# A pair-interaction tower: chunk 1 in two halves only for its first 16 tiles, later gathers spread over more steps

## The chip, the cores and the metric

The kernel runs on one core of a Trainium2 chip. The metric is device time in microseconds, from the first to the last instruction of the core and what the launch adds around it; lower is better. Engines are named as the profile names them: PE is the matrix engine (PEld its weight loads), DVE the vector engine, ACT the scalar engine, POOL the engine that issues the table gathers, SP the queue that issues the weight loads.

## The reference

For 2048 samples, 40 embedding rows of 64 numbers are looked up, one from each of 40 tables. Each of the 780 pairs of fields has its own 64x64 matrix, and gives one number per sample: row i times the matrix, times row j. These 780 numbers and 16 dense ones go through a small network.

```python
e = jnp.stack([tbl_0[ids[:, 0]], ..., tbl_39[ids[:, 39]]], axis=1)
viW = jnp.einsum('bpd,pde->bpe', e[:, i_idx], W)
z = jnp.einsum('bpe,bpe->bp', viW, e[:, j_idx])
h = jnp.concatenate([z, dense_ctx], axis=1)
h = jnp.maximum(h @ W_top1 + b_top1, 0.0)
h = jnp.maximum(h @ W_top2 + b_top2, 0.0)
y = h @ W_top3
```

## The kernel before

**Tiles, chunks and steps.** The 40 fields are 20 tiles of two fields. The 2048 samples are 4 chunks of 512, each of 4 blocks of 128 samples. A chunk is 196 steps, each one PSUM buffer of 1024 columns that PE fills and DVE multiplies (PE L1168 and L1182, DVE L1035 and L1066): 124 column steps (a column is four pairs of fields) and 72 row steps (a tile against the first 8 fields, for one block). A step's multiply on DVE raises the semaphore `prod_ready`; "product n" below is the n-th multiply, counted over all chunks from 1, and step n is the one with number n counted from 0, so that chunk 2 begins at step 196, chunk 3 at 392 and chunk 4 at 588.

**What follows a multiply.** The products of a column step are summed by PE against a band of ones (`sum_step`, L1196), two whole columns at a time. Those of a row step are summed by ACT (16 instructions with accumulation, L926), by DVE itself (L1076) or, from step 275 on, by POOL (six levels of halving, L834). ACT has three buffers for rows (`ROW_RING`): the multiply of a fourth waits until the first has been summed.

**Gathers and transposes.** POOL looks up the rows: one indirect DMA per field and block (L812), so 4 per tile for two blocks and 8 for four. The tiles 4 to 19 land in a ring of four buffers (`GRING`). PE transposes a pair of tiles (L1111), and ACT copies the result into `emb` (L880). PE, DVE and ACT each follow one written list, `ORDER`, in which a transpose stands at a step that `make_transpose_steps` works out ahead; a transpose whose gather has not landed holds up all that follows it on PE. POOL follows `POOL_ORDER`, its own list; each gather there first waits for the product whose number `issue_step` gives.

**When a gather may go.** `issue_step` takes the smaller of two: `steady`, a start and a number of steps per field (`FIRST_PART` and `FIRST_STEPS` for the second half of chunk 1, `CHUNK_STEPS` for the chunks 2 to 4), and `in_time`, which is 14 steps ahead of where the tiles are needed, with the four fields of a pair of tiles spread between the need of the pair before and their own.

**Chunk 1.** It runs in two parts of 256 samples, 98 steps each, so that work can begin with half of the gathers. A column step there is a "two": two columns with 256 samples each. The first part's gathers wait for no product. Its tiles 2 and 3 are not gathered but made by matmuls.

**The rest of a chunk.** During chunk c+1, four "top" visits of PE run the network of chunk c (L1226 to L1265); the first stands at step 21 of the chunk, right behind the transposes of tiles 10 and 11. SP loads weights (L770, 256 KB per four columns, a ring of 7) and row weights (L775, 256 KB per tile, a ring of 3), in the order of their last uses.

Of the kernel before, what the change touches and what calls it, by code (L numbers as in the profile page):

```python
# [10 lines left out]
CB = 512  # L11
CHUNKS = BATCH // CB
SUB = CB // P
# [167 lines left out]
PARTS = 2  # L181


def make_whole():
# [12 lines left out]
def make_first():  # L197

    steps = []
# [11 lines left out]
    return steps  # L214


def spread(columns, rows):
# [8 lines left out]


WHOLE = make_whole()
FIRST = make_first()
N = len(WHOLE)  # L230
assert len(FIRST) == N
STEPS = [FIRST] + [WHOLE] * (CHUNKS - 1)
# [17 lines left out]


def parts(c):
    return range(PARTS) if c == 0 else range(1)


def samples(c, q):

    width = CB // len(parts(c))
    return slice(q * width, (q + 1) * width)


def blocks_of(c, q):

    count = SUB // len(parts(c))
    return range(q * count, (q + 1) * count)


def part_of(c, n):
    return n * len(parts(c)) // N


def stream(c, q):

    return q if c == 0 else PARTS - 1 + c


STREAMS = stream(CHUNKS - 1, 0) + 1


WSLOTS = N_COLUMNS // SLOT  # L280
assert WSLOTS * SLOT == N_COLUMNS


def column_of(c, n):

    return len(parts(c)) * COLUMNS[c].index(n) % N_COLUMNS


def slot_of(c, n):

    return stream(c, part_of(c, n)) * WSLOTS + column_of(c, n) // SLOT


def make_pieces():
# [22 lines left out]

def make_loads():

    out = [(SLOT_DONE.get(x - WRING, -1), 2 * x / WRING, "slot", x) for x in range(STREAMS * WSLOTS)]  # L320
# [39 lines left out]
def make_batches():  # L360

    out = []
    for c in range(CHUNKS):
        width = len(parts(c))
        batches = []
        for q in parts(c):
            for g in range(GROUPS):
                end = Z_FIRST[g + 1] if g < LAST_GROUP else N_COLUMNS
                for m in range(Z_FIRST[g], end, SUMB * width):
# [6 lines left out]
SUMS_BEFORE = [sum(len(BATCHES[x]) for x in range(c)) for c in range(CHUNKS)]  # L376


def last_product(c, j):

    q, _, columns = BATCHES[c][j]
    return (q * N_COLUMNS + columns[-1]) // len(parts(c))

# [6 lines left out]

Z_GROUPS = {}
for c in range(CHUNKS):
    for j, (q, g, _) in enumerate(BATCHES[c]):
        Z_GROUPS[c, g, q] = j
Z_ORDER = list(Z_GROUPS)


TOPS = [(1, 0), (1, 2), (2, 0), (3, 0)]  # L400
# [63 lines left out]


# [5 lines left out]
def make_transposes():  # L471

    out = []
    for c in range(CHUNKS):
        for q in parts(c):
            new, t = [], 0
            while t < T:
# [10 lines left out]

def turned(c, step, q):

    return max(TURN_OF[c, t, q] for t in tiles_used(step))


def make_transpose_steps():
# [34 lines left out]
def make_reducers():  # L529

    rows = [c * N + n for c in range(CHUNKS) for n in ROWS[c]]
    early = [x for x in rows if x < N // PARTS and max(tiles_used(FIRST[x])) <= EARLY]
# [12 lines left out]
def make_gathers():  # L545

    order, rings, counts = [], {}, {}
    filled = {}
    for c in range(CHUNKS):
        for q in parts(c):  # L550
            for t in range(T):
# [16 lines left out]
def make_order():  # L568
# [6 lines left out]
    def add_sum():  # L575
        at, j = sums.pop(0)
        out.append(("sum", at, j))
        q, g, _ = BATCHES[at][j]
        if Z_GROUPS[at, g, q] == j:
            out.append(("copy z", at, g, q))  # L580

    for c in range(CHUNKS):
# [79 lines left out]
def pair_tower(nc, ids, first_ids, tables, w_pairs, w_rows, dense, w1, b1, w2, b2, w3, y):  # L662
# [6 lines left out]
    with ctx:  # L669
# [87 lines left out]
        def _(sp):  # L757
# [5 lines left out]
            for i, (kind, x) in enumerate(LOADS):  # L763
                if i == WRING + PIECE_RING:
                    sp.dma_start(index[:, first:], ids[:, first:]).then_inc(rest_loaded, 16)
                if kind == "slot":
                    if x >= WRING:

                        sp.wait_ge(u_ready, SLOT_DONE[x - WRING] + 1)
                    sp.dma_start(weights[:, x % WRING, :, :], w_pairs[x % WSLOTS, :, :, :]).then_inc(w_loaded[x % WRING], 16)  # L770
                else:
                    if x >= PIECE_RING:

# [5 lines left out]
        def _(pool):  # L779
# [8 lines left out]
            def gather(c, q, t, e, s):  # L788
# [3 lines left out]
                if first and t < FT:  # L792
# [1 line left out]

                        pool.wait_ge(prod_ready, (c - 2) * N + ROWS[c - 2][-1] + 1)
                    if c >= 2:
                        pool.wait_ge(rows_transposed, TURN_OF[c - 2, t, len(parts(c - 2)) - 1] + 1)
# [178 lines left out]
        def _(dve):  # L976
# [20 lines left out]
            def multiply(c, n, o):  # L997
# [4 lines left out]
                if step[0] == "row":  # L1002
# [24 lines left out]
                    if n == min(x for x in ROWS[c] if part_of(c, x) == q):  # L1027
# [58 lines left out]
        def _(pe):  # L1086
# [58 lines left out]
            def pair_step(c, n, b):  # L1145
# [27 lines left out]
                columns = step[1:3] if step[0] == "two" else [step]  # L1173
                for i, part in enumerate(columns):
                    unit = (column_of(c, n) + i) % SLOT
                    to = samples(c, i) if step[0] == "two" else slice(0, CB)
# [8 lines left out]
            def sum_step(c, j):  # L1185
                q, g, columns = BATCHES[c][j]
                pe.wait_ge(prod_ready, c * N + COLUMNS[c][last_product(c, j)] + 1)
                before = Z_ORDER.index((c, g, q)) - 1
                if before >= 0 and (j == 0 or BATCHES[c][j - 1][:2] != (q, g)):

                    pe.wait_ge(z_copied, Z_COPY[Z_ORDER[before]])
                for m in columns:
                    x, i = divmod(q * N_COLUMNS + m, len(parts(c)))
                    for h, e, bank, cg, r in PLACES[m]:
                        half = slice(e * DIM, (e + 1) * DIM)
                        last = nc.tensor.matmul(zacc[TILE * cg:TILE * cg + TILE, bank, samples(c, q)],  # L1196
                                                band[half, TILE - 1 - r:2 * TILE - 1 - r],
                                                prod[half, (c * N_COLUMNS + x) % PRING, h, samples(c, i)],
                                                start=(r == 0), stop=Z_LAST[g, bank, cg] == (m, h, e))
                last.then_inc(sums_done, 1)  # L1200

# [15 lines left out]
            def top_group(c, group, b):  # L1217
# [4 lines left out]
                if layer == 1:  # L1222
# [10 lines left out]
                    for m in (0, 1):  # L1233
                        for q in range(FULL):
                            if first + m == 0:
                                pe.wait_ge(z_copied, Z_COPY[(c, ROW_BLOCK, 0) if q >= ROW_BLOCK else
                                                            (c, q // 2, len(parts(c)) - 1)])
# [129 lines left out]
```

## Time and profile before

| what | value |
|---|---|
| median of 3 runs | 1137.32 us (1136.6 to 1139.28) |
| the profiled execution, its own time | 1141.09 us |
| its span, first to last instruction | 1139.2 us |
| PE busy | 1113.3 us, 98% |
| DVE busy | 959.1 us, 84% |
| ACT busy | 861.0 us, 76% |
| POOL busy | 740.2 us, 65% |
| granted PE clock, mean over the span | 0.994 |
| moved by DMA | 98.79 MB |

The span is one profiled execution; 1.9 us of its time lie outside the span. The column "idle before, releaser" of the profile tells what an engine waited for ahead of an instruction. POOL's busy time is that of issuing; the landing of a gather is later.

### The profile page before, as it was taken

The numbers are of one execution on the slowest core, as the hardware profiler recorded it, in microseconds if no ns is written. First come the engines' busy times: TensorE is split into PE (matmuls) and PEld (weight loads), VectorE is DVE, ScalarE is ACT, GpSimd is POOL, SyncE is SP. The second block draws the span as 40 slices with busy tenths as digits, with TensorE's granted clock in tenths as the row PEclk, the third lists the DMA queues.
The fourth block names the chain that finished last, engine by engine and source line by source line (L and its number), as shares of the span: only waits on it lengthen the run. The fifth ranks groups of instructions, "written<-read, shape, count | busy, mean of one in ns | idle before, by whom it ended". The sixth has DMA issues, their size and how long they took to land.

```text
span 1139.2 us, 52519 instructions
## 1 busy us (share of the span) xinstructions
PE 1113.3 (98%) x21300; PEld 513.5 (45%) x21300; DVE 959.1 (84%) x841; ACT 861.0 (76%) x6611; POOL 740.2 (65%) x891
## 2 busy tenths in 40 slices
PE   8799999999999999999999999999999999999999
PEld 4356766566643333333465333333355333333333
DVE  6889988999758689999977868999985878999970
ACT  2866767999949479999876655698983756699971
POOL 7767777777757447888887645788885656422310
PEclk9889999999999999999999999999999999999999
DMA  6544444554322333233322323233222233212000
GB/s 186 152 123 136 124 112 130 133 136 135 77 70 74 87 96 78 78 80 78 80 72 60 83 82 83 76 84 79 72 79 60 72 83 95 60 56 67 21 2 18
DMA packets 60956, 98.79 MB, mean 87 GB/s; under 512 B 17061, under 2 KB 17077, under 8 KB 60714
## 3 DMA queue, kind: packets, MB, share of 16 engines
q1 hardware_dynamic: 35876, 65.08, 18.6%
q0 software_dynamic: 20224, 20.75, 9.7%
q10 hardware_dynamic: 4614, 9.61, 2.7%
q8 instruction: 167, 2.74, 1.0%
q14 instruction: 75, 0.61, 0.2%
HBM read 95.37 MB, written 0.01 MB: 84 GB/s over the span
## 4 chain that ended last, share of the span: by engine, by line
PE 84%; ACT 9%; POOL 3%; issue 2%; DVE 1%; DMA 1%; DVEq 0%; ACTq 0%
PE u L1182 33%; PE u L1168 19%; PE zacc L1196 17%; ACT row_prod L926 8%; PE u L1238 7%; PE u L1111 3%; POOL gathered L812 3%; PE u L1255 2%; DVE prod L1066 1%; PE u L1226 1%; POOL first_fields L812 1%; DMA gathered<-tbl,index 1%; ACT emb L880 0%; PE u L1214 0%; DVE row_prod L1035 0%
## 5 line engine op out<-in xcount | busy, mean ns | idle before, releaser
L926 ACT ACTIVATE row_prod<-row_prod 128x64 f32<-128x64 f32 x3248 | 776.3, 243 | 53.4 <-DVE row_prod L1035 53.2
L1066 DVE TENSOR_TENSOR prod<-u,emb 128x1024 f32<-128x1024 f32 x496 | 588.8, 1217 | 79.5 <-PE u L1182 78.5
L812 POOL DMA_INDIRECT gathered<-tbl,index x512 | 486.3, 950 | 214.9 <-issue 108.0
L926 ACT ACTIVATION_READ_ACCUMULATOR row_prod<-row_prod 128x1 f32 x3248 | 615.2, 189 | 0.0
L1182 PE MATMUL u<-emb,weights 64*32 64x512 f32 (+1 forms) x9760 | 524.8, 508 | 4.6 <-issue 1.5
L1168 PE MATMUL u<-row_weights,emb 64*32 64x512 f32 (+5 forms) x5632 | 336.0, 518 | 7.8 <-ACT emb L880 2.2
L1182 PEld LDWEIGHTS u<-emb,weights 64*32 64x32 f32 x9760 | 204.1, 107 | 236.8 <-issue 119.5
L1035 DVE TENSOR_TENSOR row_prod<-u,first_fields 128x1024 f32<-128x1024 f32 x203 | 247.1, 1217 | 44.5 <-PE u L1168 41.8
L1196 PE MATMUL zacc<-prod,band 64*32 64x512 f32 (+1 forms) x4960 | 278.6, 504 | 0.6 <-DVE prod L1066 0.5
L834 POOL TENSOR_TENSOR row_prod_p<-row_prod_p 128x512 f32<-128x512 f32 (+4 forms) x210 | 129.5, 617 | 96.9 <-DVE row_prod_p L1035 91.0
L1168 PEld LDWEIGHTS u<-row_weights,emb 64*32 64x32 f32 x5632 | 115.6, 107 | 146.7 <-issue 50.1
L1196 PEld LDWEIGHTS zacc<-prod,band 64*32 64x32 f32 x4960 | 107.6, 107 | 113.8 <-issue 101.7
L812 POOL DMA_INDIRECT first_fields<-tbl,index x120 | 114.1, 951 | 40.6 <-issue 23.7
L880 ACT ACTIVATE emb<-u 128x1024 f32<-128x1024 f32 (+2 forms) x53 | 42.7, 811 | 78.7 <-PE u L1111 67.6
L1238 PE MATMUL u<-z,w12s 128*128 128x512 f32 x192 | 84.1, 594 | 0.0
L945 ACT ACTIVATE h<-u,b1s 128x512 f32<-128x512 f32 x16 | 10.6, 686 | 76.6 <-PE u L1226 41.1
L1035 DVE TENSOR_TENSOR row_prod_p<-u,first_fields 128x1024 f32<-128x1024 f32 x42 | 51.1, 1217 | 9.5 <-PE u L1168 9.5
L1035 DVE TENSOR_TENSOR row_prod_v<-u,first_fields 128x1024 f32<-128x1024 f32 x43 | 52.3, 1217 | 5.3 <-PE u L1168 4.9
L1238 PEld LDWEIGHTS u<-z,w12s 128*128 128x128 f32 x192 | 35.8, 190 | 45.1 <-issue 44.9
L1076 DVE TENSOR_REDUCE row_sums<-row_prod_v 128x16 f32<-128x1024 f32 x43 | 51.0, 1209 | 0.0
L1111 PE MATMUL u<-ident,gathered 128*128 128x128 f32 x256 | 38.0, 284 | 5.5 <-DMA gathered<-tbl,index 5.5
L1111 PEld LDWEIGHTS u<-ident,gathered 128*128 128x128 f32 x256 | 27.3, 142 | 33.9 <-issue 13.2
(41 smaller groups left out, 182.3 us busy)
## 6 DMA issues: line engine op xcount, KB each, us to landing
weights<-w_pairs SPq DMA_DIRECT2D x155, 256.0 KB
row_weights<-w_rows SPq DMA_DIRECT2D x90, 256.0 KB
gathered<-tbl,index POOLq DMA_INDIRECT x512
w12s<-w_top ACTq DMA_DIRECT2D x8, 832.0 KB
w12s<-w_top ACTq DMA_DIRECT2D x4, 512.0 KB
first_fields<-tbl,index POOLq DMA_INDIRECT x120
h<-tbl SPq DMA_DIRECT2D x2, 224.0 KB
h<-tbl ACTq DMA_DIRECT2D x2, 224.0 KB
```

What stands on the lines that cost most here:

```text
L812: pool.indirect_dma_start(out=to, out_offset=None, in_=tables[2 * t + e], in_offset=bass.IndirectOffsetOnAxis(ap=index[:, col:col + 1].bit ...
L834: nc.gpsimd.tensor_tensor(to, x[:, :, 0:width], x[:, :, width:2 * width], ALU.add).then_inc(rows_reduced_p if last else halved, 1)
L880: nc.scalar.activation(emb[:, first:first + count, at], u[:, BUFFER[o], 0:count, at], ACT.Copy).then_inc(emb_ready, 1)
L926: last = nc.scalar.activation(x, x, ACT.Copy, accum_out=row_sums[:, c % 2, s, q:q + 1])
L1035: nc.vector.tensor_tensor(result, products, x, ALU.mult).then_inc(prod_ready, 1)
L1066: nc.vector.tensor_tensor(result, products, x, ALU.mult).then_inc(prod_ready, 1)
L1076: nc.vector.tensor_reduce(row_sums[:, c % 2, s, q:q + 2 * FF], x, mybir.AxisListType.X, ALU.add).then_inc(rows_reduced_v, 1)
L1111: last = nc.tensor.transpose(u[:, b, h, s * P:(s + 1) * P], x, ident[:, :])
L1168: last = nc.tensor.matmul(u[g * TILE:(g + 1) * TILE, b, h, places], emb[half, emb_at(c, at // 2), samples_of], row_weights[half, x % PIECE ...
L1182: last = nc.tensor.matmul(u[of, b, h, to], weights[half, x % WRING, unit, of], y, start=True, stop=True)
L1196: last = nc.tensor.matmul(zacc[TILE * cg:TILE * cg + TILE, bank, samples(c, q)], band[half, TILE - 1 - r:2 * TILE - 1 - r], prod[half, (c ...
L1238: last = nc.tensor.matmul(u[:, b, m, :], w12s[:, x % 2, m * FULL + q, :], z_blocks(c, q)[:, 0, :], start=(first == 0 and q == 0), stop=(fi ...
```

## The change

Chunk 1 now has three parts. The first two are the halves, but only with the tiles 0 to 15 and the first 64 columns: 32 twos and 28 row steps, 60 steps each. The third part has all 512 samples at once: the other 60 columns, as whole columns, and the row steps of tiles 16 to 19 (16 of them); its tiles 16 to 19 are gathered in four blocks. The number of steps stays 196. The second part's gathers start at product 36 instead of 44, still two steps per field; the third part's at 100, four steps per field. Chunk 2's gathers start at 132 instead of 115 with 4.4 steps per field instead of 3.9; chunk 3's at 310 instead of 277 and chunk 4's at 510 instead of 477, with 5 instead of 4.9. The other edits carry the third part through the bookkeeping (weight slots, sums, copies of sums).

```diff
-FIRST_PART = 44
-FIRST_STEPS = 2
-CHUNK_STEPS = {1: (115, 3.9), 2: (277, 4.9), 3: (477, 4.9)}
+PART_STEPS = {1: (36, 2), 2: (100, 4)}
+CHUNK_STEPS = {1: (132, 4.4), 2: (310, 5), 3: (510, 5)}
...
 PARTS = 2
+PART_TILES, PART_COLUMNS = 16, 64
...
     for q in range(PARTS):
-        twos = [("two", *COLUMN_STEPS[m:m + 2], q) for m in range(0, N_COLUMNS, 2)]
-        rows = [("row", x[1], q * SUB // PARTS + x[2] // PARTS) for x in ROW_STEPS if x[2] % PARTS == 0]
+        twos = [("two", *COLUMN_STEPS[m:m + 2], q) for m in range(0, PART_COLUMNS, 2)]
+        rows = [("row", x[1], q * SUB // PARTS + x[2] // PARTS) for x in ROW_STEPS
+                if x[2] % PARTS == 0 and max(tiles_used(x)) < PART_TILES]
...
+    rest = [x for x in ROW_STEPS if max(tiles_used(x)) >= PART_TILES]
+    waiting, mixed = COLUMN_STEPS[PART_COLUMNS:], []
+    early = [x for x in waiting if max(tiles_used(x)) < PART_TILES]
+    mixed += early
+    waiting = waiting[len(early):]
+    for t in range(PART_TILES, T):
+        now = [x for x in rest if max(tiles_used(x)) == t]
+        ready = [x for x in waiting if max(tiles_used(x)) <= t]
+        waiting = waiting[len(ready):]
+        mixed += spread(ready, now)
...
 def parts(c):
-    return range(PARTS) if c == 0 else range(1)
+    return range(PARTS + 1) if c == 0 else range(1)
...
     here = NEEDS[c, q, i]
-    before = NEEDS[c, q, i - 1] if i else here - 4
+    before = NEEDS.get((c, q, i - 1), here - 4)
     in_time = c * N + before + j * (here - before) / 4 - 14
-    begin, every = CHUNK_STEPS[c] if c else (FIRST_PART, FIRST_STEPS)
-    steady = begin + every * f
+    begin, every = CHUNK_STEPS[c] if c else PART_STEPS[q]
+    steady = begin + every * (f - 2 * part_tiles(c, q)[0])
     return max(1, int(min(in_time, steady)))
```

## Rows read from the trace of the kernel before

**Rows 1.** The page: the span, and each engine's busy time, share and instructions.

```profile
span 1139.2 us, 52519 instructions
PE 1113.3 (98%) x21300; PEld 513.5 (45%) x21300; DVE 959.1 (84%) x841; ACT 861.0 (76%) x6611; POOL 740.2 (65%) x891
```

**Rows 2.** Stretches: start:end and length, engines' busy us (instructions), granted clock, DMA share, GB/s.

```profile
20.70:293.30 272.60, 259.49 (x7444) 163.03 (x7432) 247.53 (x216) 218.74 (x1704) 200.17 (x213) 0.97 0.48 130
293.30:566.80 273.50, 269.55 (x4542) 107.83 (x4535) 234.13 (x205) 227.46 (x1761) 197.76 (x232) 1.00 0.30 79
1000.00:1080.00 80.00, 80.00 (x1504) 27.91 (x1495) 80.00 (x72) 79.21 (x656) 19.99 (x37) 1.00 0.17 49
```

**Rows 3.** DVE by time: start, us, line, operation, count, idle before and releaser.

```profile
221.26 1.21 DVE L1076 TENSOR_REDUCE row_sums<-row_prod_v 128x16 f32<-128x1024 f32 x1
222.39 1.22 DVE L1066 TENSOR_TENSOR prod<-u,emb 128x1024 f32<-128x1024 f32 x1
```

**Rows 4.** POOL by time: the last two gathers of tile 15 in the first part.

```profile
70.33 0.94 POOL L812 DMA_INDIRECT gathered<-tbl,index  x1 [0.30 <-issue]
71.58 0.94 POOL L812 DMA_INDIRECT gathered<-tbl,index  x1 [0.30 <-issue]
```

**Rows 5.** A tile's last gather on POOL and the transposes that wait for it on PE.

```profile
26.60 0.95 POOL L812 DMA_INDIRECT gathered<-tbl,index  x1 [0.31 <-issue]
```

**Rows 6.** The same on PE, by time.

```profile
29.54 0.66 PE L1111 MATMUL u<-ident,gathered 128*128 128x128 f32 x2 [2.06 <-DMA gathered<-tbl,index]
```

**Rows 7.** The chain that ended last: start, us, what; the longest wait for a landing.

```profile
51.59 5.97 DMA gathered<-tbl,index
```

**Rows 8.** SP's waits: line, waited for, us in total, times, longest.

```profile
SPq L770 <- PE u L1182: 663.2, 147, 19.9
```

**Rows 9.** The chain: two whole columns; a batch of sums; six row sums on ACT.

```profile
351.06 1.72 PE u L1182 x32
...
353.63 0.86 PE zacc L1196 x16
...
495.58 22.93 ACT row_prod L926 x192
```

**Rows 10.** DVE by time: products 1, 36 (second of its row) and 58 (likewise).

```profile
20.73 1.23 DVE L1035 TENSOR_TENSOR row_prod<-u,first_fields 128x1024 f32<-128x1024 f32 x1 [4.26 <-PE u L1168]
...
78.12 2.35 DVE L1066 TENSOR_TENSOR prod<-u,emb 128x1024 f32<-128x1024 f32 x2
...
105.19 2.35 DVE L1066 TENSOR_TENSOR prod<-u,emb 128x1024 f32<-128x1024 f32 x2
```

**Rows 11.** DVE by time: products 63, 183, 378 and 575.

```profile
113.97 1.22 DVE L1035 TENSOR_TENSOR row_prod<-u,first_fields 128x1024 f32<-128x1024 f32 x1
...
275.33 1.21 DVE L1066 TENSOR_TENSOR prod<-u,emb 128x1024 f32<-128x1024 f32 x1
...
549.24 1.22 DVE L1066 TENSOR_TENSOR prod<-u,emb 128x1024 f32<-128x1024 f32 x1
...
821.74 1.22 DVE L1035 TENSOR_TENSOR row_prod<-u,first_fields 128x1024 f32<-128x1024 f32 x1
```

**Rows 12.** PE by time: transposes of tiles 10 and 11 in chunks 2, 3 and 4.

```profile
324.71 1.09 PE L1111 MATMUL u<-ident,gathered 128*128 128x128 f32 x8
...
592.89 1.09 PE L1111 MATMUL u<-ident,gathered 128*128 128x128 f32 x8
...
867.57 1.09 PE L1111 MATMUL u<-ident,gathered 128*128 128x128 f32 x8
```

**Rows 13.** POOL by time: seven gathers with the six levels of one row sum between.

```profile
560.42 0.94 POOL L812 DMA_INDIRECT gathered<-tbl,index  x1 [0.31 <-issue]
...
570.56 0.96 POOL L812 DMA_INDIRECT gathered<-tbl,index  x1 [0.16 <-issue]
```

**Rows 14.** DVE by time, around step 413.

```profile
597.35 2.36 DVE L1066 TENSOR_TENSOR prod<-u,emb 128x1024 f32<-128x1024 f32 x2 [0.49 <-PE u L1182]
```

**Rows 15.** The stretch right after that wait, with the columns of the second group.

```profile
57.00:64.00 7.00, 6.39 (x106) 2.94 (x114) 2.74 (x3) 4.41 (x33) 5.26 (x6) 0.53 0.37 104
```

More of the change, by code:

```diff
@@ L181 @@
 PARTS = 2
+PART_TILES, PART_COLUMNS = 16, 64
+assert all(max(tiles_used(x)) < PART_TILES for x in COLUMN_STEPS[:PART_COLUMNS])
 def make_whole():
@@ L197, in make_first @@
 def make_first():
[L202 removed]
+    steps, bounds = [], []
     for q in range(PARTS):
[L204 to L205 removed]
+        twos = [("two", *COLUMN_STEPS[m:m + 2], q) for m in range(0, PART_COLUMNS, 2)]
+        rows = [("row", x[1], q * SUB // PARTS + x[2] // PARTS) for x in ROW_STEPS
+                if x[2] % PARTS == 0 and max(tiles_used(x)) < PART_TILES]
         mixed = []
@@ L213, in make_first @@
         steps += mixed + spread(twos, rows)
-    return steps
+        bounds.append(len(steps))
+    rest = [x for x in ROW_STEPS if max(tiles_used(x)) >= PART_TILES]
[8 more added lines that the diff above has]
+        mixed += spread(ready, now)
+    assert not waiting
+    return steps + mixed, bounds
 def spread(columns, rows):
@@ L228 @@
 WHOLE = make_whole()
-FIRST = make_first()
+FIRST, PART_ENDS = make_first()
 N = len(WHOLE)
@@ L252, in parts, with halved_part, part_tiles, part_columns @@
 def parts(c):
-    return range(PARTS) if c == 0 else range(1)
+    return range(PARTS + 1) if c == 0 else range(1)
+def halved_part(c, q):
+    return c == 0 and q < PARTS
 def samples(c, q):
-    width = CB // len(parts(c))
-    return slice(q * width, (q + 1) * width)
+    width = CB // PARTS
+    return slice(q * width, (q + 1) * width) if halved_part(c, q) else slice(0, CB)
 def blocks_of(c, q):
-    count = SUB // len(parts(c))
-    return range(q * count, (q + 1) * count)
+    count = SUB // PARTS
+    return range(q * count, (q + 1) * count) if halved_part(c, q) else range(SUB)
+def part_tiles(c, q):
+    return range(T) if c else range(PART_TILES) if q < PARTS else range(PART_TILES, T)
+def part_columns(c, q):
+    return range(N_COLUMNS) if c else range(PART_COLUMNS) if q < PARTS else range(PART_COLUMNS, N_COLUMNS)
+def turned_in(c, t, q):
+    return PARTS - 1 if c == 0 and q == PARTS and t < PART_TILES else q
+def last_turned_in(c, t):
+    return turned_in(c, t, parts(c)[-1])
 def part_of(c, n):
-    return n * len(parts(c)) // N
+    return sum(n >= end for end in PART_ENDS) if c == 0 else 0
 def stream(c, q):
-    return q if c == 0 else PARTS - 1 + c
+    return q if c == 0 else PARTS + c
 STREAMS = stream(CHUNKS - 1, 0) + 1
 WSLOTS = N_COLUMNS // SLOT
-assert WSLOTS * SLOT == N_COLUMNS
+assert WSLOTS * SLOT == N_COLUMNS and PART_COLUMNS % SLOT == 0
+GIVEN_SLOTS = [x // SLOT for c in range(CHUNKS) for q in parts(c) for x in part_columns(c, q)[::SLOT]]
+FIRST_SLOT = [sum(len(part_columns(c, q)) // SLOT for c in range(CHUNKS) for q in parts(c) if stream(c, q) < x)
+              for x in range(STREAMS)]
 def column_of(c, n):
-    return len(parts(c)) * COLUMNS[c].index(n) % N_COLUMNS
+    q = part_of(c, n)
+    before = sum(part_of(c, x) < q for x in COLUMNS[c])
+    return part_columns(c, q)[0] + (COLUMNS[c].index(n) - before) * (PARTS if halved_part(c, q) else 1)
 def slot_of(c, n):
-    return stream(c, part_of(c, n)) * WSLOTS + column_of(c, n) // SLOT
+    q = part_of(c, n)
+    return FIRST_SLOT[stream(c, q)] + (column_of(c, n) - part_columns(c, q)[0]) // SLOT
 def make_pieces():
@@ L318, in make_loads @@
 def make_loads():
-    out = [(SLOT_DONE.get(x - WRING, -1), 2 * x / WRING, "slot", x) for x in range(STREAMS * WSLOTS)]
+    out = [(SLOT_DONE.get(x - WRING, -1), 2 * x / WRING, "slot", x) for x in range(len(GIVEN_SLOTS))]
     out += [(PIECE_DONE.get(x - PIECE_RING, -1), 2 * x / PIECE_RING - 1, "piece", x) for x in range(len(PIECES))]
@@ L363, in make_batches @@
     for c in range(CHUNKS):
-        width = len(parts(c))
         batches = []
         for q in parts(c):
+            width = PARTS if halved_part(c, q) else 1
+            here = part_columns(c, q)
             for g in range(GROUPS):
-                end = Z_FIRST[g + 1] if g < LAST_GROUP else N_COLUMNS
-                for m in range(Z_FIRST[g], end, SUMB * width):
+                begin = max(Z_FIRST[g], here.start)
+                end = min(Z_FIRST[g + 1] if g < LAST_GROUP else N_COLUMNS, here.stop)
+                for m in range(begin, end, SUMB * width):
                     batches.append((q, g, range(m, min(m + SUMB * width, end))))
@@ L376, with product_of @@
 SUMS_BEFORE = [sum(len(BATCHES[x]) for x in range(c)) for c in range(CHUNKS)]
+def product_of(c, q, m):
+    if halved_part(c, q):
+        x, half = divmod(m, PARTS)
+        return q * PART_COLUMNS // PARTS + x, half
+    return m, 0
 def last_product(c, j):
     q, _, columns = BATCHES[c][j]
-    return (q * N_COLUMNS + columns[-1]) // len(parts(c))
+    return product_of(c, q, columns[-1])[0]
 PRODUCT_SUMMED = {}
@@ L394, with copied_before, last_copy @@
 for c in range(CHUNKS):
-    for j, (q, g, _) in enumerate(BATCHES[c]):
-        Z_GROUPS[c, g, q] = j
+    for j, (q, g, columns) in enumerate(BATCHES[c]):
+        if columns[-1] + 1 in (*Z_FIRST, N_COLUMNS):
+            Z_GROUPS[c, g, q] = j
 Z_ORDER = list(Z_GROUPS)
+def copied_before(c, j):
+    done = [x for x in Z_ORDER if (x[0], Z_GROUPS[x]) < (c, j)]
+    return done[-1] if done else None
+def last_copy(c, g):
+    return max(x for x in Z_ORDER if x[:2] == (c, g))
 TOPS = [(1, 0), (1, 2), (2, 0), (3, 0)]
@@ L489, in turned @@
 def turned(c, step, q):
-    return max(TURN_OF[c, t, q] for t in tiles_used(step))
+    return max(TURN_OF[c, t, turned_in(c, t, q)] for t in tiles_used(step))
 def make_transpose_steps():
@@ L531, in make_reducers @@
     rows = [c * N + n for c in range(CHUNKS) for n in ROWS[c]]
-    early = [x for x in rows if x < N // PARTS and max(tiles_used(FIRST[x])) <= EARLY]
+    early = [x for x in rows if x < PART_ENDS[0] and max(tiles_used(FIRST[x])) <= EARLY]
     on_vector = set(early[EARLY_EVERY - 1::EARLY_EVERY])
@@ L550, in make_gathers @@
         for q in parts(c):
-            for t in range(T):
+            for t in part_tiles(c, q):
                 if (c, q) == (0, 0) and t in MADE:
@@ L1026, in multiply @@
                             dve.wait_ge(rows_reduced, r - ROW_RING + 1)
-                    if n == min(x for x in ROWS[c] if part_of(c, x) == q):
+                    if n == min(x for x in ROWS[c] if part_of(c, x) == q) and 0 in part_tiles(c, q):
                         for t in range(FT):
@@ L1175, in pair_step @@
                     unit = (column_of(c, n) + i) % SLOT
-                    to = samples(c, i) if step[0] == "two" else slice(0, CB)
+                    to = samples(0, i) if step[0] == "two" else slice(0, CB)
                     for h, g in itertools.product((0, 1), range(TILES)):
@@ L1187, in sum_step @@
                 pe.wait_ge(prod_ready, c * N + COLUMNS[c][last_product(c, j)] + 1)
-                before = Z_ORDER.index((c, g, q)) - 1
-                if before >= 0 and (j == 0 or BATCHES[c][j - 1][:2] != (q, g)):
-                    pe.wait_ge(z_copied, Z_COPY[Z_ORDER[before]])
+                before = copied_before(c, j)
+                if before and (j == 0 or BATCHES[c][j - 1][:2] != (q, g)):
+                    pe.wait_ge(z_copied, Z_COPY[before])
                 for m in columns:
-                    x, i = divmod(q * N_COLUMNS + m, len(parts(c)))
+                    x, i = product_of(c, q, m)
                     for h, e, bank, cg, r in PLACES[m]:
```

14 lines of the change are left out of this document (7 added, 7 removed).

## The prediction

> **What bounds the kernel now.** Read the page's busy line first [rows 1]: PE is busy 98% of the span. As matmuls overlap, a share alone proves little; the stretches say more [rows 2]. At 1000 to 1080 us PE and DVE are both busy all the time: 72 DVE instructions in 80 us. DVE by time gives its pace: a multiply starts 1.13 us after the instruction before it [rows 3]. Chunk 2 is full on PE (269.6 of 273.5 us), so a wait of PE there has nothing to hide behind, and what PE loses there is not won back. Chunk 1 alone has slack (259.5 of 272.6 us).
>
> Now POOL: a gather starts 1.25 us after the one before it, with or without a wait [rows 4]. So a tile costs 5 us for two blocks, 10 for four. Last, the wait of a transpose: tile 6's last gather starts at 26.60 and PE's transposes at 29.54, after 2.06 us idle "<-DMA gathered" [rows 5, 6]: about 2.7 us to land, once 5.97 [rows 7]. Pair steps with all they need stood behind that transpose and did not run: the list holds.
>
> So the question is POOL's calendar against PE's.
>
> **The weights saved.** 15 weight slots and 4 row pieces fewer, 256 KB each, 4.9 MB; and fewer weight loads on PE. Worth nothing: SP waits for PE to free slots [rows 8], not PE for SP; two whole columns take 1.72 us [rows 9], as the same numbers in twos do. If that cover were gone, 19 loads would move by at most their ring's lead.
>
> **Entry into part 2: a wait of PE.** Part 2 has to start 38 steps earlier. Its first gather waits for product 36, done at 78.12 + 2.35 = 80.5 us [rows 10]; before step 24 the lists are the same, and up to there the mix hardly differs. POOL has by then been free since 71.58 + 1.25 [rows 4]: 7.7 us given away. At step 58 the list has the transposes of part 2's tiles 2 to 7 in a row, because a row of part 2 needs tiles 0 to 3 and its first columns 5 to 7. These tiles, with 0 and 1, are 32 gathers: the last starts at 80.5 + 31 x 1.25 = 119.3 and lands at 122 (125 with the longest landing). PE is there when product 58 is done, 105.19 + 2.35 = 107.5 [rows 10]: it waits 14.5 us, with steps 58 and 59 behind it. Eight gathers later (tiles 8 and 9, transposed after step 61) land at 132; PE is there after four steps, about 127.5: 4.5 us more. So product 63, done at 115.2 before [rows 11], is done near 135: +20 us.
>
> **What comes back until step 183.** Before, 63 to 183 took 276.5 - 115.2 = 161.3 us [rows 11]. After, part 2 has 57 steps left: DVE's 57 multiplies and 6 row sums are 63 x 1.13 = 71 us; ACT has 22 of the 28 rows, at 22.93 / 6 = 3.8 us each [rows 9], 84 us from 128 on, and its three buffers let DVE be ahead by some 11: step 120 at about 208. The third part is columns first of all: up to step 183, 50 columns with 0.86 each and half a batch of sums, 0.43 [rows 9], 13 rows of 0.86 and four transposes of 1.1 [rows 12] make 80 us on PE (DVE: 65 x 1.13 = 73). Product 183 at 288, against 276.5: **+11.5**; from DVE's floor alone (nothing lost) it would be +3, with every small loss as before +19.
>
> **Chunk 2's entry.** Before, `steady` had the gathers out early and POOL ran through. Now `steady` has fallen behind `in_time`: the fields of tiles 6 and 7 all go at product 183, those of 8 to 11 by 204. That is 48 gathers before the transposes of tiles 10 and 11 (step 217): the last starts 47 x 1.25 = 58.8 us after the first, which itself waits 1.3 for tile 5's rest; with landing 62.8 us. Before, product 183 to those transposes took 324.7 - 276.5 = 48.2 [rows 11, 12]. **+14.6**, spread over the transposes after steps 194, 205 and 216. Bounds: 11 (PE's own work 50 us, POOL on time) to 18.
>
> **Chunks 3 and 4's entries.** Tile 7 at 379, tiles 8 to 11 by 400: 40 gathers, and one row sum and a half on POOL between. Six levels add 10.14 - 6 x 1.25 = 2.6 us [rows 13], so 50 + 3.5 + 2.7 = 56.2 us after product 378. POOL is late by then: five steps (6.0 us at 1.2) bring four gathers and half a row sum, 6.24 us; over 14 fields that is 3, and 1 at the start: 60.2. PE gets there at 597.4 less one step [rows 14] against 550.5 [rows 11], 46.5, and has one pair's transposes more in the stretch: 47.6. **+12.6** (9.6 to 17). In chunk 4 tile 6's half joins in at 575: 43 x 1.25 + 3.5 + 2.7 + 4 = 63.9 against 867.6 - 823.0 = 44.6 [rows 11, 12] and two more pairs, 46.8: **+17.1** (14 to 22).
>
> **The clock.** After the wait that ended at 57.6 the granted clock was 0.53 over 57 to 64 us, half speed (1.2 GHz) for nearly all of it, and DVE had three instructions in 7 us [rows 15]. Most of that half-speed time can lie inside a wait. I take 1.5 us for each of four groups of waits, **+6** (0 to 12).
>
> **Relief.** While PE waits, ACT empties its queue, which ended the chain for 22.93 us in chunk 2 [rows 9]; fewer rows at chunk 1's end. **-3** (0 to -8), an estimate by the 4 us that PE is idle in chunk 2 [rows 2].
>
> **Sum.** 11.5 + 14.6 + 12.6 + 17.1 + 6 - 3 = 58.8 us on a span of 1139.2. The profiled execution took 1141.1, 3.8 over the median, 0.3%; on the median 1137.3 + 58.8 = 1196. Low ends together give +30 (1168), high ends some +88, with all at once unlikely.
>
> **Two rules beside it.** The Trainium skill, "DMA: Bandwidth & Descriptors", Anatomy of one DMA, gives a fixed 2.0 us for a DMA of this kind; the rows here show 2.9 from start to use and once 5.97. By 2.0 each of the four groups would be 0.7 us shorter, the sum 3 us less. The Trainium skill, "TensorE: Matmul & The Clock Gate", section on the array's sub-arrays, says that PE's queue can pull weight loads ahead of matmuls in flight; if that reached past a waiting transpose, the first wait would shrink by the two steps behind it, some 2.4 us. The row of the waiting transposes speaks against it, with 2.06 us idle and steps ready behind it [rows 6].
>
> **Rivals.**
> 1. Only part 2's entry waits; the later gathers turn out to be in time. For it: each pair is issued 14 steps ahead by the rule's own arithmetic, some 17 us against 10 for one tile. Against: the pairs queue behind each other. Price: 3 to 20 us, likeliest 13 with the clock: 1150.
> 2. Faster: POOL has room. If product 36 came when POOL is free and the first waits vanished, steps 98 to 196 of before, which took longer than 1.13 us each, could tighten; chunk 1's own PE slack is 272.6 - 259.5 = 13 us [rows 2]: 1124. It decides at 32 gathers in the 27 us between products 36 and 58, that is at 0.85 us per gather instead of 1.25; nothing shows that.
> 3. Dearer: the clock falls at each of the ten waits, and ACT, with a row in every second step from 60 to 90, holds DVE up as well. Price: 12 for the clock, 8 for ACT, the high ends of the entries: 1225.
>
> **How the numbers follow.** Forecast 0.78, rival 1 0.10, rival 2 0.05, rival 3 0.05, no change 0.02. The range reaches from inside rival 1's reach, 1158, past the forecast's sum of bounds to 1217. 0.2% is about what a measurement of this kernel can tell from none: slower 0.93, within 0.02, faster 0.05.
>
> **What would show it.** In the profile after: PE idle "<-DMA gathered" of 12 to 18 us near 108 to 122, then 4 more near 130; POOL's first part-2 gather released by DVE's product at 80 to 81 us; clock at half in these places; waits of PE at the transposes before steps 195, 206, 217, 402, 413, 598 and 609, some 15, 13 and 17 us per chunk; product 183 near 288. The forecast falls if part 2's gathers are out before 80 us, if a gather takes under 1 us, or if PE runs pair steps past a waiting transpose.

## The result, and the profile after

The changed kernel takes 1226.8 us (median of 8 runs, 1225.4 to 1227.7) against 1137.8 us (8 runs, 1136.6 to 1140.8) of the kernel before beside it: a ratio of 1.0778, 95% interval 1.0766 to 1.0790. It is 89 us slower. The profiled execution took 1224.4 us, with a span of 1222.6; the one of before, 1141.1 and 1139.2 [rows 1]. So the two traces differ by 83.4 us, and the rest of the 89 is that the profiled run of before lay 3.3 over the 1137.8 and this one 2.4 under its median.

The page's busy line of after, in the columns of rows 1:

```profile
span 1222.6 us, 49597 instructions
PE 1125.0 (92%) x19860; PEld 480.5 (39%) x19860; DVE 958.9 (78%) x841; ACT 862.1 (71%) x6608; POOL 739.7 (61%) x891
```

PE was busy 98% of the span and is now busy 92%. Its idle time rose from 25.9 us (1139.2 - 1113.3) to 97.6, by 71.7; its busy time rose by 11.7 although it has 1440 instructions fewer. The two together are the 83.4. PE's waits of the whole span name the idle part (line, what it waited for, us in total, times, longest); first the kernel before, then after:

```profile
PE u L1111 <- DMA gathered<-tbl,index: 5.5, 3, 2.8
```

```profile
PE u L1179 <- DMA gathered<-tbl,index: 43.7, 11, 8.9
PE u L1282 <- POOL row_sums L902: 24.2, 2, 12.3
```

Transposes that wait for a gather: 38.2 us more. The second line has nothing beside it in the kernel before: the transposes of the row sums (L1282, "turn" below) wait twice for a row sum on POOL, 24.2 us. The two make 62.4 of the 71.7 us. The busy part is the clock. Stretches around the waits, columns as in rows 2 (the last but two is the granted clock):

```profile
111.30:124.95 13.65, 5.41 (x84) 2.79 (x92) 1.58 (x2) 1.82 (x4) 10.32 (x11) 0.50 0.14 28
316.10:326.30 10.20, 5.65 (x88) 3.27 (x95) 1.23 (x1) 4.50 (x31) 7.76 (x9) 0.50 0.22 53
602.80:609.60 6.80, 4.88 (x40) 1.77 (x44) 1.23 (x1) 1.02 (x1) 5.08 (x6) 0.50 0.24 47
619.90:633.50 13.60, 3.73 (x48) 2.79 (x52) 0.00 (x0) 2.49 (x15) 11.68 (x15) 0.50 0.12 23
896.40:906.60 10.20, 6.06 (x76) 2.66 (x80) 1.23 (x1) 1.02 (x1) 7.67 (x9) 0.50 0.25 53
916.80:930.40 13.60, 4.79 (x73) 3.74 (x81) 0.00 (x0) 2.96 (x19) 11.59 (x15) 0.50 0.13 23
```

Each of the six lies at 0.50, half speed (1.2 GHz), in and after a wait of PE. Over the span the mean granted clock is 0.968 against 0.994; at half speed that is 2 x 0.032 x 1222.6 = 78 us against 14. PE was busy in 41 of these 78 us, and in 12.8 of the 14; half of the difference is 14 us, which covers the 11.7. In the ten traces of this case PE's busy time lies between 1113.3 and 1128.3 us; less half of what falls at half speed it lies between 1103.7 and 1108.3.

Where along the list the time goes is read from DVE's products. Six rows of after, DVE by time (start, us; of a row "x2" the second product ends it):

```profile
131.89 1.23 DVE L1134 TENSOR_TENSOR prod<-u,emb 128x1024 f32<-128x1024 f32 x1 [2.60 <-PE u L1250]
...
294.45 2.50 DVE L1134 TENSOR_TENSOR prod<-u,emb 128x1024 f32<-128x1024 f32 x2
...
362.25 1.22 DVE L1134 TENSOR_TENSOR prod<-u,emb 128x1024 f32<-128x1024 f32 x1 [0.64 <-PE u L1250]
...
582.21 2.35 DVE L1134 TENSOR_TENSOR prod<-u,emb 128x1024 f32<-128x1024 f32 x2
...
654.71 1.23 DVE L1134 TENSOR_TENSOR prod<-u,emb 128x1024 f32<-128x1024 f32 x1 [0.36 <-PE u L1250]
...
964.52 1.23 DVE L1134 TENSOR_TENSOR prod<-u,emb 128x1024 f32<-128x1024 f32 x1 [9.97 <-PE u L1250]
```

They are products 63, 183, 217, 378, 413 and 610. Before, the products 63, 183, 378 and 575 stand in rows 11 and 413 in rows 14 (the first of its row), and 217 and 610 are these:

```profile
324.88 1.23 DVE L1066 TENSOR_TENSOR prod<-u,emb 128x1024 f32<-128x1024 f32 x1 [1.34 <-PE u L1182]
...
881.15 1.23 DVE L1066 TENSOR_TENSOR prod<-u,emb 128x1024 f32<-128x1024 f32 x1 [9.97 <-PE u L1182]
```

The rest of the table is read from the same view.

| product n | end before | end after | behind | since the row above |
|---|---|---|---|---|
| 63 (entry into part 2) | 115.2 | 133.1 | 17.9 | +17.9 |
| 120 (end of part 2) | 194.3 | 215.2 | 20.9 | +3.0 |
| 183 (chunk 1 nearly out) | 276.5 | 296.9 | 20.4 | -0.5 |
| 217 (entry of chunk 2) | 326.1 | 363.5 | 37.4 | +17.0 |
| 378 | 550.5 | 584.6 | 34.1 | -3.3 |
| 413 (entry of chunk 3) | 598.6 | 655.9 | 57.3 | +23.2 |
| 575 | 823.0 | 878.2 | 55.2 | -2.1 |
| 610 (entry of chunk 4) | 882.4 | 965.7 | 83.3 | +28.1 |

From 610 to the end nothing is added. All of the loss lies in four entries.

The rows of those entries. POOL by time, answering rows 4: the last gather of part 1 and the first of part 2, which DVE's product 36 releases.

```profile
71.77 0.94 POOL L880 DMA_INDIRECT gathered<-tbl,index  x1 [0.31 <-issue]
78.94 0.94 POOL L880 DMA_INDIRECT first_fields<-tbl,index  x1 [6.22 <-DVE prod L1134]
```

PE by time, answering rows 6: the transposes that wait, of part 2, then of the chunks 2 to 4.

```profile
110.35 0.44 PE L1179 MATMUL u<-ident,gathered 128*128 128x128 f32 x2 [3.44 <-DMA gathered<-tbl,index]
115.32 0.66 PE L1179 MATMUL u<-ident,gathered 128*128 128x128 f32 x2 [4.53 <-DMA gathered<-tbl,index]
120.20 0.69 PE L1179 MATMUL u<-ident,gathered 128*128 128x128 f32 x2 [4.21 <-DMA gathered<-tbl,index]
130.32 0.44 PE L1179 MATMUL u<-ident,gathered 128*128 128x128 f32 x2 [1.93 <-DMA gathered<-tbl,index]
320.65 1.11 PE L1179 MATMUL u<-ident,gathered 128*128 128x128 f32 x4 [7.80 <-DMA gathered<-tbl,index]
604.72 1.11 PE L1179 MATMUL u<-ident,gathered 128*128 128x128 f32 x4 [4.61 <-DMA gathered<-tbl,index]
629.77 1.94 PE L1282 MATMUL u<-ident,row_sums 128*128 128x128 f32 x8 [12.34 <-POOL row_sums L902]
900.54 1.11 PE L1179 MATMUL u<-ident,gathered 128*128 128x128 f32 x4 [8.91 <-DMA gathered<-tbl,index]
925.61 1.94 PE L1282 MATMUL u<-ident,row_sums 128*128 128x128 f32 x8 [11.87 <-POOL row_sums L902]
```

In the chunks 3 and 4 the longest wait is not for a gather at all. POOL by time ahead of the wait that ends at 629.77:

```profile
619.71 0.95 POOL L880 DMA_INDIRECT gathered<-tbl,index  x1 [0.30 <-issue]
620.67 1.26 POOL L902 TENSOR_TENSOR row_prod_p<-row_prod_p 128x512 f32<-128x512 f32 x1
...
629.41 0.22 POOL L902 TENSOR_TENSOR row_sums<-row_prod_p 128x16 f32<-128x16 f32 x1
```

It is the last of chunk 2's row sums that POOL has (step 386, whose product was done at 595.6). It stands in POOL's one list behind the gathers of tiles 6 to 9 of chunk 3, which were late; so it was begun at 620.67 and done at 629.63, and with it the turn, the network of chunk 2 and all that stands behind on PE.

That this row stands so late is itself of the change. The two rows ahead of each top visit go to DVE, every fourth of the others from step 275 on to POOL, and the visits stand at transposes, which the calendar moves (chunk 3's first visit stood at step 430, which is not its step 21, and now stands at 413). By the lists of the two kernels chunk 2's last row on POOL was step 380 and is now 386, and chunk 3's 576 and 582. At the old places these sums would stand nine gathers earlier in POOL's list, which at 1.25 us each is 11 us, most of the 12.34 and 11.87. That is an estimate: no run has the new calendar with the old rows.

With PE held by the turn, the gathers that the forecast had as the bound of chunk 3's entry came in time. The last one of tile 11 on POOL, and the transposes of tiles 10 and 11 on PE, without a wait:

```profile
644.80 0.95 POOL L880 DMA_INDIRECT gathered<-tbl,index  x1 [0.30 <-issue]
654.57 1.09 PE L1179 MATMUL u<-ident,gathered 128*128 128x128 f32 x8
```

Behind its entry part 2 lost 3.0 us more and won nothing back. The stretch from product 63 to 120, and that of the third part up to 183 (columns as in rows 2: PE, PEld, DVE, ACT, POOL):

```profile
133.10:215.20 82.10, 72.70 (x1998) 40.57 (x1984) 71.43 (x64) 81.46 (x671) 39.23 (x42) 0.99 0.42 116
215.20:297.00 81.80, 79.33 (x1429) 30.41 (x1435) 76.18 (x67) 49.62 (x382) 53.94 (x59) 1.00 0.30 74
```

ACT is busy 81.5 of 82.1 us in part 2, and its row sums are the chain there (share by line, 133 to 215 us):

```profile
by line: ACT row_prod L994 94.1%; PE zacc L1264 2.2%; ACT emb L948 1.8%; PE u L1236 1.4%; ACT z L961 0.7%; issue 0.0%; PE u L1250 0.0%
```

### The profile page after: what moved, and what is told of

It is laid out like the page before. It is cut to its first block, busy times and chain, and to the rows that moved or that the text cites. A ratio compares the mean times of both kernels' runs of the same rounds, so it can differ in the third digit from the quotient of the medians.

```text
span 1222.6 us, 49597 instructions
## 1 busy us (share of the span) xinstructions
PE 1125.0 (92%) x19860; PEld 480.5 (39%) x19860; DVE 958.9 (78%) x841; ACT 862.1 (71%) x6608; POOL 739.7 (61%) x891
## 4 chain that ended last, share of the span: by engine, by line
PE 67%; ACT 10%; POOL 10%; issue 6%; DVE 5%; DMA 2%; DVEq 0%; POOLq 0%; ACTq 0%
PE u L1250 26%; PE u L1236 15%; PE zacc L1264 14%; ACT row_prod L994 10%; POOL gathered L880 8%; PE u L1306 7%; DVE prod L1134 3%; PE u L1323 2%; PE u L1179 2%; DMA gathered<-tbl,index 1%; DVE row_prod L1103 1%; POOL first_fields L880 1%; PE u L1294 1%; POOL row_prod_p L902 1%; PE u L1282 1%
## 5 line engine op out<-in xcount | busy, mean ns | idle before, releaser
L1134 DVE TENSOR_TENSOR prod<-u,emb 128x1024 f32<-128x1024 f32 x496 | 589.2, 1217 | 153.2 <-PE u L1250 151.3
L1103 DVE TENSOR_TENSOR row_prod<-u,first_fields 128x1024 f32<-128x1024 f32 x203 | 247.1, 1217 | 62.4 <-PE u L1236 55.0
L1250 PEld LDWEIGHTS u<-emb,weights 64*32 64x32 f32 x8816 | 177.5, 107 | 266.0 <-issue 131.7
L1264 PEld LDWEIGHTS zacc<-prod,band 64*32 64x32 f32 x4480 | 95.3, 108 | 125.6 <-issue 114.6
L880 POOL DMA_INDIRECT first_fields<-tbl,index x120 | 114.3, 953 | 41.5 <-issue 24.2
```

Of the source, the lines that this page charges most:

```text
L880: pool.indirect_dma_start(out=to, out_offset=None, in_=tables[2 * t + e], in_offset=bass.IndirectOffsetOnAxis(ap=index[:, col:col + 1].bit ...
L1103: nc.vector.tensor_tensor(result, products, x, ALU.mult).then_inc(prod_ready, 1)
L1134: nc.vector.tensor_tensor(result, products, x, ALU.mult).then_inc(prod_ready, 1)
L1250: last = nc.tensor.matmul(u[of, b, h, to], weights[half, x % WRING, unit, of], y, start=True, stop=True)
```

## The experiments

Each is named by the beginning of its label (e1 to e6, e8, e9) and given with its edit against the kernel named. "Behind" always means: later than the same product of the kernel before. The first four are one run each, beside 1138.02 us of the kernel before on the same chip.

**The calendar and the parts, taken apart.** First the changed kernel with the calendar of the chunks 2 to 4 as it was, then the kernel before with the new calendar alone.

The first, against the changed kernel:

```diff
-CHUNK_STEPS = {1: (132, 4.4), 2: (310, 5), 3: (510, 5)}
+CHUNK_STEPS = {1: (115, 3.9), 2: (277, 4.9), 3: (477, 4.9)}
```

The second, against the kernel before:

```diff
-CHUNK_STEPS = {1: (115, 3.9), 2: (277, 4.9), 3: (477, 4.9)}
+CHUNK_STEPS = {1: (132, 4.4), 2: (310, 5), 3: (510, 5)}
```

> The changed kernel with the old start and pace of the gathers of chunks 2 to 4: (115, 3.9), (277, 4.9), (477, 4.9); the three parts of chunk 1 stay. Theory A (POOL's calendar holds the time at each chunk's entry): the entries of chunks 3 and 4, which lost 22 and 28 us, lose nothing; chunk 2's is won back only in part, since POOL comes free of chunk 1's third part near product 131, at 231 us, and 96 gathers of 1.25 us end near 351, 9 us sooner than now: 1226.8 - 22 - 28 - 9 = 1168, give or take 6. Theory B (the three parts themselves, with their other order of steps and tops, hold the time): 1210 or more.

Measured: 1175.4 us, 51 less than the changed kernel. Product 63 is 20.1 behind, 183 30.7, 217 34.5, and 34.4 up to the end: the entries of the chunks 3 and 4 cost nothing any more, and the turn waits for no row sum. Theory A holds, 7 us short: between products 143 and 150 this kernel lost 8 us that the changed one had not. PE's waits there (235 to 275 us) are one:

```profile
PE u L1179 <- DMA first_fields<-tbl,index: 4.3, 1, 4.3
```

The gathers of tiles 16 to 19 wait for products 100 to 128 and stand in POOL's list ahead of chunk 2's, which might go from 115; tile 0 was gathered 25 us after its product. The granted clock was 0.81 over the 18 us around it.

> The kernel before with the new start and pace of the gathers of chunks 2 to 4 alone: (132, 4.4), (310, 5), (510, 5). Theory A: all three entries wait as in the changed kernel, 17 + 22 + 28 us, less some 5 that come back inside the chunks: 1137.8 + 62 = 1200, give or take 8. Theory B (the pace does harm only behind the three parts): 1137 to 1145.

Measured: 1197.9 us. The calendar alone, on the kernel before, costs 60 us, and both of its kinds of wait are there without the three parts:

```profile
PE u L1111 <- DMA gathered<-tbl,index: 31.6, 9, 9.1
PE u L1214 <- POOL row_sums L834: 24.0, 2, 12.2
```

From product 378 to 413 it loses 23.9 us, from 575 to 610 28.6, as the changed kernel does (23.2 and 28.1). At chunk 2 it loses less, 12.4 from 183 to 217 against 17.0. So the losses at the entries of the chunks 3 and 4 belong to the calendar alone, with the rows on POOL that it moves.

**Part 2's gathers earlier.**

```diff
-PART_STEPS = {1: (36, 2), 2: (100, 4)}
+PART_STEPS = {1: (24, 2), 2: (100, 4)}
```

> The changed kernel with the second part's gathers from product 24 on instead of 36. POOL then goes on when it is free of the first part, near 72.8 us instead of 78.9. Theory A: the waits at steps 58 and 62 end 6 us earlier and the whole chain behind them moves by as much: 1226.8 - 6 = 1221, product 183 at 291. Theory C (after the entry ACT's row sums or later waits set the pace, and swallow it): within 2 us of 1226.8.

Measured: 1221.2 us. The time is theory A's, 5.6 under the median of the changed kernel; its trace is 3.2 shorter. Product 63 comes 3.2 us earlier than in the changed kernel's trace, 120 and 183 both 4.6. One trace of each is little here. The four with the start at product 36 (the changed kernel, e1, e4, e9) have product 63 at 133.1 to 136.2 us, the four with 24 (e3, e5, e6, e8) at 129.2 to 129.9, on average 5.2 earlier. So the start at product 36 gave away POOL's idle time, and no more: the wait is that of a POOL with 1.25 us per gather. Product 57 is 5.0 us later than in the changed kernel's trace; but e4, with the same part 1 as that kernel, has it 3.3 later too, so that this is in good part what the traces vary by.

**The row sums that the turn waits for, off POOL.** In the chunks 2 and 3 no row of the last 30 steps is summed by POOL; ACT sums it.

```diff
-    on_pool = set(others[POOL_EVERY - 1::POOL_EVERY])
+    on_pool = {x for x in others[POOL_EVERY - 1::POOL_EVERY] if x // N == CHUNKS - 1 or x % N < N - 30}
```

> The changed kernel with the row sums of the last 30 steps of chunks 2 and 3 (three rows each) taken from POOL and given to ACT. In the changed kernel PE waited 12.3 and 11.9 us at the transposes of the row sums for POOL's last row sum, which stands behind late gathers in POOL's list. Theory D (that queueing is a loss of its own, on top of the gathers'): these two waits vanish and the gathers, 2.6 us per row sooner, land just in time: 1226.8 - 20 = 1207. Theory E (the landings bound the entry all the same, and take the wait's place): 1226.8 - 2 x 3.4 = 1220.

Measured: 1205.0 us, 21.8 less, with theory D. From 378 to 413 it loses 11.4 in place of 23.2, from 575 to 610 13.0 in place of 28.1. PE's waits have no row sum among them. At chunk 3's entry the landings did not take their place, and PE's one long wait there (604.88) is for a copy on ACT, which was still summing rows: a cost of this edit. At chunk 4's entry the waits for gathers come to 5.9 us, against 8.9 in the changed kernel; 3.1 of them are at the tiles 8 to 11, where the turn's wait had covered them:

```profile
604.88 1.96 PE L1250 MATMUL u<-emb,weights 64*32 64x512 f32 x16 [5.21 <-ACT emb L948]
...
L1179 PE MATMUL u<-ident,gathered 128*128 128x128 f32 x40 | 6.6, 298 | 5.9 <-DMA gathered<-tbl,index 5.9
L1282 PE MATMUL u<-ident,row_sums 128*128 128x128 f32 (+1 forms) x12 | 1.7, 280 | 0.0
```

(The first is PE by time; the others are PE's groups of 830 to 980 us: busy, mean ns | idle before, releaser.) The edit also takes 2.6 us per row off POOL ahead of these gathers, so it does not price the wait for the sums apart from the gathers.

**A calendar that never holds POOL up.** The next two ran beside 1138.7 us of the kernel before. The first has all starts as early as they may be; the second is the same with more row sums of chunk 1 on DVE.

Against the changed kernel:

```diff
-PART_STEPS = {1: (36, 2), 2: (100, 4)}
-CHUNK_STEPS = {1: (132, 4.4), 2: (310, 5), 3: (510, 5)}
+PART_STEPS = {1: (24, 2), 2: (60, 2)}
+CHUNK_STEPS = {1: (100, 3.9), 2: (277, 4.9), 3: (477, 4.9)}
```

And against that one:

```diff
-VECTOR_EVERY = 5
+VECTOR_EVERY = 3
```

> The changed kernel's three parts with a calendar that never holds POOL back in chunk 1: second part from product 24, third from 60 with two steps per field, chunk 2 from 100 with 3.9, chunks 3 and 4 as before the change. Theory A (what is left of the loss under the old calendar, 34 us by product 217, is POOL held back by the products that its gathers wait for): POOL ends chunk 2's tile 11 near 318 us, before PE needs it; what stays is the wait at step 58, about 7 us, 4 more at step 62 and some 2 to 5 for ACT in part 2: product 217 is 11 to 16 us later than before the change, the whole 1138 + 13 = 1151. Theory B (the three parts cost what the old calendar showed, whatever the gathers do): 1170 to 1176.

Measured: 1183.2 us (2 runs), 45 over the kernel before, where neither theory had it. Up to product 97 the forecast nearly held: product 63 14.0 behind, 97 17.0. Then product 100 is 44.8 behind, and 42.2 of it are left at the end. PE by time there:

```profile
183.50 1.12 PE L1179 MATMUL u<-ident,gathered 128*128 128x128 f32 x4 [7.29 <-DMA gathered<-tbl,index]
193.60 1.09 PE L1179 MATMUL u<-ident,gathered 128*128 128x128 f32 x4 [8.99 <-DMA gathered<-tbl,index]
203.58 1.12 PE L1179 MATMUL u<-ident,gathered 128*128 128x128 f32 x4 [8.89 <-DMA gathered<-tbl,index]
```

And POOL:

```profile
157.83 0.94 POOL L880 DMA_INDIRECT gathered<-tbl,index  x1 [0.30 <-issue]
161.12 0.94 POOL L880 DMA_INDIRECT gathered<-tbl,index  x1 [2.35 <-DVE prod L1134]
...
201.07 0.94 POOL L880 DMA_INDIRECT gathered<-tbl,index  x1 [0.30 <-issue]
```

Tiles 16 to 19 may go from product 60 on, and PE's list has their transposes early for that reason. But in POOL's list they stand behind tile 15 of part 2, whose last gather `in_time` holds until product 86; the 32 gathers began at 162.4, one by one, 41 us after their product. A start that is free by its number alone is not free: the list's order decides, and PE's list had believed the number.

> The same with every third row sum of chunk 1 on DVE instead of every fifth (26 instead of 19). Theory F (ACT's row sums set the pace of part 2: ACT was busy 81.6 of 82.2 us there in the changed kernel): about four of part 2's 22 rows leave ACT, 15 us of it, DVE gains 4.5, and part 2 ends 5 us sooner: 1147. Theory G (part 2 runs as fast as DVE and PE let it, ACT only follows): 1151 or up to 5 us later, since DVE has seven instructions more.

Measured: 1185.7 us (2 runs), 2.5 later than e5, with three rows off ACT, not four. It lies with theory G. As a test of what ACT costs in part 2 it says little, since e5's gathers hold the end of part 2; e9 below is the cleaner one.

**The third part behind the second, and ACT relieved.** Four runs each, beside 1138.56 us of the kernel before.

The first of them, against the changed kernel:

```diff
-PART_STEPS = {1: (36, 2), 2: (100, 4)}
-CHUNK_STEPS = {1: (132, 4.4), 2: (310, 5), 3: (510, 5)}
+PART_STEPS = {1: (24, 2), 2: (86, 3.9)}
+CHUNK_STEPS = {1: (119, 3.9), 2: (277, 4.9), 3: (477, 4.9)}
```

> The changed kernel with one thing different, when the gathers go: part 2 from product 24 (two steps per field), the third part from 86 (3.9 per field), chunk 2 from 119 (3.9), chunks 3 and 4 from 277 and 477 (4.9) as before the change. e5 had the third part from 60, listed behind tile 15 of part 2, which may not go before product 84; POOL stood still from 136 to 158 us and gave 27 us away at product 97. Theory L (what e5 lost is the order in POOL's list and nothing in the three parts themselves): product 63 is 12 to 15 us behind the kernel before, 97 and 183 both 15 to 20 behind, and nothing is added behind that: 1155, between 1150 and 1160. Theory S (the three parts cost PE or the transposes more by themselves, as e1's further 8 us between products 143 and 150 may show): product 183 25 or more behind, 1165 or more.

Measured: 1163.1 us, ratio 1.0212 (1.0195 to 1.0229). Product 63 is 14.2 behind, 97 17.4, 183 17.8: theory L up to there, and the 27 us of e5 and the 8 us of e1 are gone with nothing but the starts, which now come in the order in which POOL's list has the gathers. Another 3.6 us come between 183 and 217, which theory L had not (e1 has 3.7 there); in that stretch PE has no wait for a gather, and the clock is 0.94 over its second half, 3.4 us at half speed right behind a wait of 2.7 us for a copy on ACT. That makes at most half of them; the rest is open. This is the best of the versions with three parts, and it is still slower than the kernel before: what is left is the entry into part 2 (14.2 us), 3.2 more up to product 97, and these 3.6. It was not run together with the edit of e9.

The second, against the changed kernel too:

```diff
     on_vector.update([x for x in rows if x < N and x not in early][VECTOR_EVERY - 1::VECTOR_EVERY])
+    second = [x for x in rows if PART_ENDS[0] <= x < PART_ENDS[1]]
+    on_vector = on_vector - set(second) | set(second[2::3])
```

> The changed kernel, with DVE summing 9 of the 28 rows of part 2 itself, in place of 6, so that ACT has 19 in place of 22: 3 x 3.8 = 11 us less for ACT and 3 x 1.13 = 3.4 more for DVE between products 63 and 120. Theory M (ACT alone holds part 2 up: its sums are 92% of the chain there and it is busy 81.6 of 82.2 us): product 120 comes 5 to 8 us earlier than 215.2, and about 1221 in all, since chunk 2's gathers hang on product numbers. Theory N (PE with 72.8 and DVE with 71.5 us of work for steps that need one another stand right behind ACT; e6, which had ACT's rows thinned in the same way, ran from product 63 to 97 in 47.7 us against 47.4): product 120 within 2 us of 215.2, in all 1225 to 1229.

Measured: 1221.8 us, ratio 1.0729 (1.0711 to 1.0746), 5.0 less than the changed kernel. Product 120 comes 4.4 earlier than there, 130 6.1 and 183 6.0. Part 2 from product 63 to 120, in this kernel's own times:

```profile
134.06:210.81 76.75, 71.00 (x1975) 40.92 (x1958) 74.22 (x66) 73.03 (x598) 37.64 (x41) 1.00 0.45 120
```

It took 76.8 us in place of 82.1. That is theory M, a little under its 5 to 8 us at product 120: with ACT relieved, DVE takes its place (74.2 of 76.8 us busy, in place of 71.4 of 82.1). ACT held part 2 up by 5 to 6 us.

## Why the forecast had the sign and not the size

Forecast +58.8 and 1196 us; it became +83.4 in the traces and 1226.8 us. The sign came from the mechanism that was forecast: PE waits for gathers that POOL can't issue earlier, and the list holds PE. But at the entries of the chunks 2 to 4 these waits are 21.9 us, where 44.3 were forecast, and what made up the rest, the wait for row sums and PE's work at half speed, was not in the working or was put too low. All but 0.5 of the 21.9 also stand in one place per chunk, before the steps 195, 391 and 587, of which only 195 had been named. Point by point:

**The weights saved.** Worth nothing, as forecast: SP's waits for PE to free weight slots grew from 663.2 us [rows 8] to 728.9.

**Entry into part 2: +20 forecast, +17.9 measured.** The first gather went at 78.9 us, released by product 36 (80.5 forecast); the text had given gathers before 80 us as a sign against it, but product 36 released it all the same. Tile 7's last started at 117.83, and PE went on at 120.20 (122 forecast): 2.4 us from start to use, against 2.9 in rows 5 and 6, of which the working took 2.7. PE waited 12.2 us, and 1.9 near 130 where 4 were forecast. The four traces with this start have +17.9 to +21.0, so that the size was right. The Trainium skill's fixed 2.0 us ("DMA: Bandwidth & Descriptors", Anatomy of one DMA) is 0.4 below the measured one, my 2.7 is 0.3 above. PE ran nothing past the waiting transposes: product 58 was done at 106.8, 59 at 124.2.

**What comes back until step 183: -8.5 forecast, +2.5 measured.** This step failed. The working had ACT's 22 rows from 128 us on and let DVE be 11 steps ahead, and so part 2 done at 208; ACT's 22 rows ran from 136.4 to 222.8. They began 8 us late, behind the sum of step 57, a row of part 1 (131.3 to 135.1), they took 86 us in place of 84, and DVE ended 7.6 us ahead of ACT in place of 4. So part 2 was done at 215.2, and took 82.1 us from 63 to 120 in place of 73. e9 puts 5 to 6 us of the 11 on ACT. The price of it, 8 us, stood in the third rival, which got a chance of 0.05. The third part took 81.8 us from 120 to 183 against 80 forecast.

**Chunk 2's entry: +14.6 and 1.5 for the clock forecast, +17.0 measured.** Right in its sum, not in its kind. PE waited 8.3 us for gathers, and was busy 8.0 us longer between the products 183 and 217 (54.8 against 46.8), with one pair's transposes more and a granted clock of 0.90. It is the parts and the calendar together (e2: 12.4 by the calendar alone).

**The entries of the chunks 3 and 4: +12.6 and +17.1 forecast, with 1.5 each for the clock; +23.2 and +28.1 measured.** This is the larger failure, 19 us in the two. PE waited 4.6 and 8.9 us for gathers and 12.3 and 11.9 for row sums, and was busy 5.6 and 7.4 longer. POOL's calendar itself came nearly as forecast: tile 11's last gather started 60.2 and 62.4 us after the products 378 and 575, with 57.5 and 61.2 forecast. But it did not bound the entry: PE came to those tiles 7 to 8 us after they had landed. The working counted the row sums on POOL as work that makes the gathers late. It did not ask who waits for those row sums. POOL is one list: when the gathers in it fall behind, the row sums behind them do too, and the turn on PE needs them (12.34 and 11.87 us). e4 takes that away and leaves 11.4 and 13.0 us. It moves work from POOL to ACT as well, so that the gathers' own price is not shown apart; what was missed is the second customer of the queue, and that the calendar moves its rows.

**The clock: +6 forecast, 0 to 12.** PE's busy time is 11.7 us more with fewer instructions, and by its time at half speed the clock cost 14: about twice what was put, at the upper bound or over it. The waits of the turn had not been counted, and each of them brought its stretch at half speed too.

**Relief: -3 forecast.** -3.3 within chunk 2 and -2.1 within chunk 3.

**Sum of the misses**, with 1.5 of the clock in each entry: part 2's entry -3.6, what comes back +11.0, chunk 2 +0.9, chunks 3 and 4 +9.1 and +9.5, relief -2.4: 24.5, which is 83.3 - 58.8. What the clock cost beyond 1.5 each is in the entries here.

**The range** ended at 1217, below the time, and not past the sum of its bounds, as the text has it: the high ends, +88, end at 1225. The text called that unlikely; two of the terms lay above their own high end (chunk 3 and 4: 17 and 22, each with up to 3 for the clock), because what moved them was not in the working.

**Rivals.** That only part 2's entry waits fell with the waits of the changed kernel at the later entries, and with e2; that POOL has room fell with e3, where the gathers go as early as POOL can and 1.25 us each still leave product 63 late. The third had 1225 for 1226.8, at a chance of 0.05: what it says of ACT and of the clock came true, but it has no wait for row sums, so that its nearness is in part luck.

## What to carry to other kernels

Before a start in one engine's queue is moved, list every kind of work in that queue and who waits for each: here 24 us of waits came from sums that only stood behind the delayed transfers. Count a stretch with each engine that feeds it by itself, and let no slack be won back that an engine with 22 rows of 3.8 us doesn't have. And a start number is worth only what the list ahead of it lets through: e5 and e8 have the same parts and differ by 20 us, because e5's earlier numbers put PE's transposes where POOL could not yet have the gathers. Look, too, for what else is placed by the number that is moved: here the rows that POOL sums.

## What had not been expected of the chip

A wait costs more than its length. The 12.3 us of the turn lay in a stretch of 13.6 us at a granted clock of 0.50, and the eight transposes that ended it took 1.94 us, against 1.09 for the same eight in e1, which had no wait there. Over the whole kernel some 62 us of added waits came with 64 us more at half speed, in 28 of which PE was busy, and 11.7 us more of busy time on PE.
